# Layer-2 weight fills: PSUM written with a step of four, copied to SBUF in runs of 16 bytes

### What does this kernel compute?

```python
# B = 128 batches, 32 rows of 128 features each; cond_8 is (128, 8)
x = x + layer0(x, cond_8)      # shared MLP and the top 2 of 8 expert MLPs per batch
x = x + layer1(x, cond_8)      # base product and an adapter
# layer 2
masked_w = weight * mask[None, :, :]                   # (8, O, T)
w_bot = jnp.einsum('bg,got->bot', cond_8, masked_w)    # one O x T weight per batch
x = x + jnp.einsum('bnt,bot->bno', x, w_bot) + bias
x = x + layer3(x, cond_8)      # the MLP of the expert with the largest condition
```

### What does the change do?

The four outputs of a fill no longer lie one behind the other in the bank. Each matmul writes its 128 batches with a step of four fp32 values, so that the four outputs of a batch are neighbours. The copy still reads the bank from front to back. It now writes `wbot` in runs of four values (16 bytes), 512 bytes apart, where it wrote 128 single values 512 bytes apart for each output.

```diff
+        def fill_of(n):
+            return bank(n).rearrange("p (b o) -> p b o", o=OB)
+
...
             def gen_even(fills):
                 for n in fills:
                     act.wait_ge(gen_mm, n + 1)
-                    act.copy(wbot[:, :, gen_out(n):gen_out(n) + OB].rearrange("p b o -> p o b"),
-                             bank(gen_bank(n)).rearrange("p (o b) -> p o b", o=OB)).then_inc(gen_act, 1)
+                    act.copy(wbot[:, :, gen_out(n):gen_out(n) + OB], fill_of(gen_bank(n))).then_inc(gen_act, 1)
...
             def gen_odd(fills):
                 for n in fills:
                     dve.wait_ge(gen_mm, n + 2)
-                    dve.tensor_copy(wbot[:, :, gen_out(n + 1):gen_out(n + 1) + OB].rearrange("p b o -> p o b"),
-                                    bank(gen_bank(n + 1)).rearrange("p (o b) -> p o b", o=OB)).then_inc(gen_dve, 1)
+                    dve.tensor_copy(wbot[:, :, gen_out(n + 1):gen_out(n + 1) + OB], fill_of(gen_bank(n + 1))).then_inc(gen_dve, 1)
...
                     for k in range(OB):
                         for half in range(2):
                             row = 64 * half
-                            last = pe.matmul(ps[:, gen_bank(n + half), k * B:(k + 1) * B], wstk[row:row + KY, gen_out(n) + k, :],
+                            last = pe.matmul(fill_of(gen_bank(n + half))[:, :, k], wstk[row:row + KY, gen_out(n) + k, :],
                                              ystk[row:row + KY, :], start=True, stop=True)
```

### Where does the old version spend its time?

The page is one execution under the profiler, slowest core; times in us unless marked ns, Lnnn a source line. Parts: engine busy times, 40 slices in busy tenths (PEclk is TensorE's granted clock), DMA queues, the critical chain, the costliest instruction groups (busy, mean ns, idle before and its releaser), DMA issues.

```text
span 461.7 us, 10199 instructions
## 1 busy us (share of the span) xinstructions
PE 387.3 (84%) x2284; PEld 328.7 (71%) x2285; DVE 307.3 (67%) x629; ACT 226.5 (49%) x510; POOL 235.3 (51%) x892
## 2 busy tenths in 40 slices
PE   2868979949889999999999999858985899998860
PEld 2645647739767889989999999735763788887750
DVE  3788787746877776777767776796968455554530
ACT  5655546524434455555555555696530354453430
POOL 1645535431476667867787777515993532332100
PEclk9998999988999999999999999955997799999995
DMA  7728786564745788999666664070000011111111
GB/s 266 311 69 297 254 264 277 238 265 183 256 151 185 258 250 257 260 299 276 236 247 260 263 226 194 11 264 0 1 5 1 6 26 27 28 28 26 24 27 29
DMA packets 20692, 75.54 MB, mean 164 GB/s; under 512 B 7516, under 2 KB 12892, under 8 KB 15966
## 3 DMA queue, kind: packets, MB, share of 16 engines
q1 hardware_dynamic: 20672, 75.31, 47.3%
HBM read 59.39 MB, written 15.90 MB: 163 GB/s over the span
## 4 chain that ended last, share of the span: by engine, by line
DVE 31%; ACT 18%; PE 15%; issue 14%; SPq 11%; POOL 4%; DMA 4%; DVEq 1%; POOLq 0%; ACTq 0%
DVE ps L878 12%; PE ps L1141 10%; SPq L406 9%; ACT hidden_hi L582 8%; DVE ps L863 4%; ACT hidden_hi L563 3%; ACT w_bot L621 3%; DVE hidden_lo L867 3%; DVE hidden_lo L882 3%; ACT gelu_out L577 3%; DMA expert_weights<-expert_weights_split 2%; SPq L398 1%; DMA b<-in_b_layer 1%; POOL x_lo L490 1%; PE ps L1363 1%
## 5 line engine op out<-in xcount | busy, mean ns | idle before, releaser
L1141 PE MATMUL ps<-tile_x,expert_weights 128*128 128x384 f32 x672 | 145.8, 345 | 12.0 <-issue 6.6
L1141 PEld LDWEIGHTS ps<-tile_x,expert_weights 128*128 128x128 f32 x672 | 115.9, 190 | 26.0 <-DVE hidden_lo L882 14.5
L461 POOL TENSOR_TENSOR residual<-residual,tile_out 128x32 f32 x336 | 73.5, 259 | 56.7 <-DVE tile_out L888 56.7
L582 ACT CAST hidden_hi<-ps 128x384 fp32r<-128x384 f32 x112 | 53.8, 481 | 94.2 <-DVE ps L878 91.6
L882 DVE TENSOR_TENSOR hidden_lo<-ps,hidden_hi 128x384 fp32r<-128x384 f32 x112 | 62.4, 557 | 49.1 <-ACT hidden_hi L582 46.7
L1141 PE MATMUL ps<-hidden_hi,expert_weights 128*128 128x384 f32 x224 | 75.7, 338 | 1.0 <-DVE hidden_lo L882 1.0
L1141 PE MATMUL ps<-x_hi_lo,shared_weights 128*128 (+1 forms) x192 | 57.2, 424 | 20.7 <-DVE hidden_lo L867 11.8
L451 POOL CAST tile_x<-x_hi_lo 128x64 fp32r x336 | 63.3, 244 | 20.2 <-issue 20.1
L878 DVE TENSOR_TENSOR ps<-gelu_out,ps 128x384 f32<-128x384 f32 x112 | 62.5, 558 | 8.6 <-PE ps L1141 6.3
L1141 PEld LDWEIGHTS ps<-x_hi_lo,shared_weights 128*128 128x128 f32 x192 | 36.4, 197 | 35.1 <-DVE hidden_lo L867 18.7
L577 ACT ACTIVATE gelu_out<-ps 128x384 f32<-128x384 f32 x112 | 55.7, 497 | 5.9 <-PE ps L1141 5.9
(11 more groups left out here) (165 smaller groups left out, 634.5 us busy)
## 6 DMA issues: line engine op xcount, KB each, us to landing
expert_weights<-expert_weights_split SPq DMA_DIRECT2D x28, 1536.0 KB, 6.4
expert_weights_split<-expert_weights SPq DMA_DIRECT2D x8, 1536.0 KB, 8.8
weight_stage<-in_w_layer SPq DMA_DIRECT2D x8, 768.0 KB, 5.8
w_hi_lo<-in_w_layer SPq DMA_DIRECT2D x8, 384.0 KB, 6.2
out<-tile_out SPq DMA_DIRECT2D x152, 16.0 KB, 1.4
x_raw<-in_x_feature SPq DMA_DIRECT2D x4, 512.0 KB, 6.3
layer_weight_parts<-w_parts SPq DMA_DIRECT2D x3, 256.0 KB, 7.4
w_stack<-layer_weight_parts SPq DMA_DIRECT2D x2, 384.0 KB
```

The lines of the kernel that those rows point to most:

```text
L461: last = pool.tensor_tensor(row, row, zs[:, par, q, :], ALU.add)
L582: act.copy(hh[:, c, 0:NT], bank(2 * c + 1, NT)).then_inc(f_hi, 1)
L1141: last = pe.matmul(out, w[a], m[b], start=start and n == 0, stop=stop and n == 2)
```

### What were the times without the change?

| what | us |
|---|---|
| median of 3 runs (461.94 to 465.27) | 462.4 |
| the profiled execution, own time | 463.43 |
| its span | 461.7 |
| TensorE matmul busy in the span | 387.3 (84%) |
| VectorE busy | 307.3 (67%) |
| ScalarE busy | 226.5 (49%) |
| GpSimd busy | 235.3 (51%) |

### What was predicted before the run?

The prediction took the fill copies, not TensorE, to bound the stretch before layer 2: 4.9 us from the block of eleven, 1.1 and 1.0 behind it, 7 at most, less 1.6, gives 5.4 us and 457.0 us, range 453.5 to 464.0.

### Faster or slower?

The kernel now needs 1.5% less time.

The kernel took 456.21 us (median of 4 runs, 455.85 to 457.12) beside 463.08 us for the kernel before (4 runs, 461.94 to 465.27). The ratio is 0.9849 with a 95% interval of 0.9807 to 0.9891, so about 7 us or 1.5% faster.

What follows compares the result with a forecast made beforehand.

Steps and rivals of the forecast that it cites:

- The copies bound the stretch: Between 298.4 and 323.7 us, eight fill matmuls take 0.61 us, then TensorE waits for ScalarE's copies, 1.15 us each.
- A copy would take about 0.7 us: PSUM-to-SBUF fill copies, written in runs of four, fall from 1.12 us undisturbed to about 0.7, near a packed copy's 0.69.
- The block of eleven would give 4.9 us: Eleven back-to-back fill copies per engine after the routed experts shrink from 12.6 to 7.7 us if both reach 0.7.
- The fills behind the block would give 2.1 us: Fills after the eleven, before layer 2: two give 1.1 us and the last two 1.0; the middle one is half hidden.
- the next two fills: The two fills right behind the eleven, 2.50 us, were to give 1.1 us.
- the last two: The final two fills, read as what layer 2 waits for, were to give 1.0 us.
- 1.6 us were taken off for stepped writes and for waits that move to GpSimd's subtractions: Deduction from the 7 us at most, for TensorE's step of four into PSUM and waits moving to GpSimd; leaves 5.4 us.
- The sum: Over the fills up to layer 2: 4.9, 1.1 and 1.0 us, 7 at most, less 1.6, gives 5.4 us.
- TensorE was thought to be near its limit: Per fill pair TensorE would have 0.7 us with 0.61 busy, so even a small slowdown makes it the limit.
- The way to 472 us: Stepped fill matmuls three times as long: 1.8 us per pair, sixteen pairs cost 10 us more; slower by over 1% 0.13.

### Why was the prediction right?

The main cause of the gain is the way the copies write SBUF. A copy that wrote 512 single fp32 values, 512 bytes apart, took at least 1.12 us; one that writes 128 runs of four takes 0.59 us on ScalarE and 0.68 us on VectorE. With only this part of the change (matmuls packed, PSUM read with a step of 512 bytes) the kernel took 457.46 us beside 464.27 us for the kernel before, ratio 0.9855. With only the matmuls' part (a step of four in PSUM, single values written to SBUF) it took 464.5 us, ratio 1.001. The measured 456.21 us lies 0.8 us under the forecast of 457.0.

The time was closer than the gain. The forecast took 5.4 us off 462.4 us; the gain was 6.87 us, from 463.08. The 0.7 us between the two starting times hid part of the difference.

- **The copies bound the stretch.** The prediction read that from eight matmuls in 0.61 us beside a copy every 1.15 us, and from a chain that ran through ScalarE's copies. It held: halving the copies took 6.41 us off ScalarE's block of eleven and, with what came behind it, 7.44 us off the path from the first fill to layer 2 (25.31 to 17.87 us).
- **A copy would take about 0.7 us.** The price was taken from a packed copy of the same shape, 0.69 us on VectorE. Measured: 0.68 on VectorE and 0.59 on ScalarE. Runs of 16 bytes are as good as packed writes here.
- **The block of eleven would give 4.9 us.** It gave 6.41 us on ScalarE and 5.90 on VectorE. The sum used eleven times 0.7 us, but successive copies overlap: eleven VectorE copies of 0.68 us end within 6.67 us and start 0.60 us apart. A pace taken from pairs of copies in a row would have been nearer than a single record's length.
- **The fills behind the block would give 2.1 us.** The path from the block's end to layer 2 became 1.25 us shorter (12.21 to 10.96 us), but the shorter copies have little part in it. With the same copies and packed matmuls, whose trace has TensorE at 1.2 GHz there, it was 11.97 us, only 0.24 less than before; with the copies' part alone 11.84. The prediction took the next two fills at 1.1 us. They left the chain, 2.33 us of it, but three layer-1 products (1.66 us with packed matmuls, 0.98 in the changed kernel at the higher clock) and VectorE's `adapter_h` (0.70 us), which waits for them, took their place. It took the last two, which it read as what layer 2 waits for, at 1.0 us. Nine layer-1 matmuls run beside those copies and stand in the chain instead, with 2.43 us before and 2.28 us after.
- **1.6 us were taken off for stepped writes and for waits that move to GpSimd's subtractions.** Waits did move, but to the layer-1 products and `adapter_h`; GpSimd's subtraction stands in the chain once before (1.27 us) and once after (1.36 us). They took nearly all of the 2.1 us. The step cost the path 0.31 us up to the end of the block, and with it the clock stayed up longer, which gave 1.01 us back (11.97 to 10.96 us). So the path's 7.44 us are 6.50 us in the block with packed matmuls, 0.24 behind it, 0.31 lost and 1.01 won.
- **The sum was better than its parts, which is luck.** The block was put 1.6 us too low, the fills behind it 1.9 us too high, the clock's 1.0 us was left out, and 1.6 us were taken off where the step itself cost 0.3.
- **TensorE was thought to be near its limit**, with 0.61 of 0.7 us busy per pair. The 0.61 us were read at 1.2 GHz and include the time of the first matmul to come through. At 2.4 GHz, the clock over the changed block, eight stepped matmuls need 0.44 us of the 0.60 that a pair of copies takes; packed ones need 0.22. With packed matmuls under the same copies (they then fill the wrong places and only serve for timing) the kernel took 456.66 us. At 1.2 GHz eight stepped ones would need about 0.8 us (an estimate: in the run with the step alone sixteen took 1.83 us and eight 1.04), and TensorE would have set the pace.
- **The way to 472 us** needed stepped matmuls three times as long. The time from one to the next is twice that of packed ones; a row of eight is 1.5 times as long at full clock (0.61 against 0.40 us) and 1.7 times at half (1.04 against 0.61).

The clock is what the prediction left out. In the changed kernel TensorE's matmul rows leave no gap over the block, and the granted clock stays at 2.4 GHz until about 310 us. With packed matmuls the rows show 0.20 us idle per pair, and the clock is at 1.2 GHz from about 304 to 314 us. The other traces go the same way, one trace each: with stepped matmuls and runs of 8 bytes the clock falls at about 309 us, with packed matmuls and the copies' part alone at 304, and under the slow copies at 305 stepped against 301 packed. In total times it doesn't rise above the spread. Whether single writes closer together than 512 bytes would cost the same as here wasn't tried, and no run tells the length of the runs from the order in which the values are written.

### What carries over to other kernels?

When a copy changes the order of data, let neighbouring values be neighbours in the SBUF destination, even if the read side then has the large step: here the PSUM read with a step of 512 bytes was free and the single-value SBUF write nearly doubled the copy. Two values side by side are nearly enough for VectorE. Moving the step into a matmul's output doubles the time per matmul and is harmless only while TensorE has that slack, at the clock that it gets there. The copies' part alone gave the same gain, so the step in the matmuls was not needed.

A long row of matmuls without a gap does not prove that TensorE is the limit. The rows of its weight loads, or the times at which the matmuls start, show whether it still waits.

### What did the runs show of the hardware?

- Copies of 128x512 fp32 from PSUM to SBUF, writes 512 bytes apart. The shortest with single values took 1.12 us on either engine. With runs of two the median was 0.72 us (VectorE) and 0.79 (ScalarE, its shortest 0.68), with runs of four 0.68 and 0.59. The Trainium skill, page "Advanced Engine Details and Errata", section "Memory Cachelines", says SBUF has lines of 16 bytes and "Need at least two hits on a cacheline to absorb SRAM access latency". By that rule runs of two should be enough. The traces nearly agree for VectorE; ScalarE with runs of two stays 0.1 (shortest) to 0.2 us (median) above its 0.59.
- Reading PSUM with a step of 512 bytes cost neither engine anything: 587 and 678 ns, as with a packed read. With single-value writes, a lone VectorE copy whose PSUM read also steps by 16 bytes took 1.26 us against 1.12. The copy's write is the same in both, but these are single records, and the block of eleven took 12.57 us either way.
- A matmul of 128 columns pays for a step in its PSUM output: at 2.4 GHz eight more in a row add 0.44 us stepped and 0.22 packed. The row of eight is 0.61 against 0.40 us at 2.4 GHz and 1.04 against 0.61 at 1.2. A step of two values costs the same as one of four: sixteen matmuls last 1.05 us at 2.4 GHz with either. The Trainium skill, page "PSUM — Partial Sum Buffer", section "Specifications (TRN2)", gives PSUM lines of 8 bytes and says a non-contiguous pattern slows matmuls significantly; the traces agree in direction and put the size at twice the time per matmul.
- Slower matmuls went with a clock that fell later. With stepped writes TensorE's matmul rows had no gaps and it kept 2.4 GHz some 6 us longer than with packed ones. The traces show that it happens; what the clock answers to they don't.
